# A convolution's newest tap and bias moved from VectorE to ScalarE

### What is the reference?

```python
xz = jnp.einsum('bld,ed->ble', x, in_proj_w)
xi, z = jnp.split(xz, 2, axis=-1)
xc = jnp.transpose(xi, (0, 2, 1))
xc = lax.conv_general_dilated(xc, conv_w, window_strides=(1,), padding=[(D_CONV - 1, 0)],
                              feature_group_count=D_INNER, dimension_numbers=('NCH', 'OIH', 'NCH'))
xc = xc + conv_b[None, :, None]
xc = _silu(jnp.transpose(xc, (0, 2, 1)))
x_dbl = jnp.einsum('bld,ed->ble', xc, x_proj_w)
...
delta = jax.nn.softplus(jnp.einsum('blr,dr->bld', dt, dt_proj_w) + dt_proj_b)
```

### What was edited?

After its copy, ScalarE makes a second pass over the same PSUM bank: it multiplies by the newest tap's weight, adds the bias and writes the result where VectorE's first instruction wrote it. Its signal moves to the second instruction. VectorE's first instruction and its wait for Silu go away, and the counts of the semaphore between its instructions go from three to two for each chunk.

```diff
                 for c in range(IC):
                     act.wait_ge(xi_mm, SEED + IC * b + c + 1)
                     act.wait_ge(conv_done, SEED + IC * (b - 1) + c + 1)
-                    nc.scalar.activation(xi[:, c, TAPS - 1:], bank[c % 2][:, :], ACT.Copy).then_inc(xi_out, 1)
+                    nc.scalar.activation(xi[:, c, TAPS - 1:], bank[c % 2][:, :], ACT.Copy)
+                    nc.scalar.activation(conv[:, c, :], bank[c % 2][:, :], ACT.Identity, bias=conv_b[:, c:c + 1],
+                                         scale=conv_w[:, c, TAPS - 1:TAPS]).then_inc(xi_out, 1)
...
             def convolve(b):
                 for c in range(IC):
                     dve.wait_ge(xi_out, SEED + IC * b + c + 1)
-                    dve.wait_ge(xc_done, SEED + IC * (b - 1) + c + 1)
-                    w = TAPS - 1
-                    nc.vector.tensor_scalar(conv[:, c, :], xi[:, c, w:w + L], conv_w[:, c, w:w + 1],
-                                            conv_b[:, c:c + 1], ALU.mult, ALU.add).then_inc(conv_st, 1)
                     for k in range(1, TAPS):
                         w = TAPS - 1 - k
-                        dve.wait_ge(conv_st, SEED + (TAPS - 1) * (IC * b + c) + k)
+                        if k > 1:
+                            dve.wait_ge(conv_st, SEED + (TAPS - 2) * (IC * b + c) + k - 1)
                         nc.vector.scalar_tensor_tensor(
                             conv[:, c, :], xi[:, c, w:w + L], conv_w[:, c, w:w + 1], conv[:, c, :], ALU.mult,
                             ALU.add).then_inc(conv_done if k == TAPS - 1 else conv_st, 1)
```

### What does the profiler show before the change?

How to read it: one execution, slowest core, us unless ns; L and a number is a source line. 1 busy time by engine, 2 the same in 40 slices (tenths; PEclk the granted TensorE clock), 3 DMA queues, 4 the chain that set the end, 5 groups by cost and what they waited for, 6 DMA issues and landing times.

```text
span 1346.4 us, 17207 instructions
## 1 busy us (share of the span) xinstructions
PE 1114.9 (83%) x5106; PEld 615.8 (46%) x5107; DVE 899.7 (67%) x1393; ACT 684.0 (51%) x1191; POOL 611.1 (45%) x335
## 2 busy tenths in 40 slices
PE   6655178887888788887999999999966999999990
PEld 2221023343333234344333434434446999999980
DVE  4888699999999999966766667666155223223225
ACT  3555446546555655633666565675622344344322
POOL 0122599899899899943405023000003333333322
PEclk9887599899899999997999999999986999999995
DMA  5100110300300110027335344320491111111105
GB/s 177 64 1 1 75 72 0 125 0 17 125 0 16 64 60 16 0 90 238 127 101 167 111 135 137 96 84 10 182 376 40 36 39 35 35 39 35 35 28 191
DMA packets 60773, 107.02 MB, mean 79 GB/s; under 512 B 11690, under 2 KB 40554, under 8 KB 58410
## 3 DMA queue, kind: packets, MB, share of 16 engines
q1 hardware_dynamic: 48474, 89.44, 19.7%
q0 software_dynamic: 3744, 10.23, 2.4%
q10 hardware_dynamic: 8504, 6.74, 1.6%
HBM read 84.10 MB, written 24.46 MB: 81 GB/s over the span
## 4 chain that ended last, share of the span: by engine, by line
PE 51%; issue 11%; DVE 11%; POOL 10%; DMA 2%; ACT 2%; ACTq 1%; DVEq 0%; POOLq 0%; SPq 0%
PE bank L1023 11%; PE bank L1034 10%; POOL arena L1353 8%; PE bank L840 5%; PE bank L853 4%; PE bank L828 4%; PE bank L744 4%; PE bank L842 4%; DVE arena L1555 3%; DVE arena L1513 3%; PE bank L811 2%; PE bank L795 2%; PE bank L867 1%; PE bank L921 1%; PE bank L720 1%
## 5 line engine op out<-in xcount | busy, mean ns | idle before, releaser
L1353 POOL TENSOR_TENSOR arena<-arena 128x1024 f32<-128x1024 f32 x128 | 297.4, 2355 | 2.9 <-POOL arena L1346 2.6
L1513 DVE TENSOR_TENSOR_SCAN arena<-bank,arena 128x1024 f32<-128x1024 f32 x128 | 291.4, 2285 | 9.1 <-ACT bank L1144 9.1
L744 PE MATMUL bank<-arena,cst 128*128 128x512 f32 x512 | 246.3, 615 | 0.4
L1590 DVE CUSTOM_DVE_ANT_0 arena<-bank,arena 128x512 bf16<-128x512 f32 x256 | 173.0, 689 | 93.4 <-PE bank L828 92.2
L1144 ACT ACTIVATE bank<-arena 128x511 f32 (+1 forms) x256 | 165.5, 680 | 135.6 <-DVE arena L1513 135.3
L1192 ACT ACTIVATE arena<-bank 128x512 f32<-128x512 f32 x256 | 150.9, 598 | 114.7 <-PE bank L842 101.3
L720 PE MATMUL bank<-arena,onehot 96*128 (+1 forms) x256 | 81.4, 401 | 108.0 <-DVE arena L1555 94.7
L1290 ACT ACTIVATE arena<-bank,arena 128x128 f32<-128x128 f32 x312 | 88.9, 367 | 142.1 <-PE bank L1023 142.1
L1023 PE MATMUL bank<-arena 128*128 128x128 f32 x1248 | 148.2, 278 | 0.0
L744 PEld LDWEIGHTS bank<-arena,cst 128*128 128x128 f32 x512 | 100.5, 197 | 99.5 <-issue 82.9
L1023 PEld LDWEIGHTS bank<-arena 128*128 128x128 f32 x1248 | 145.0, 195 | 0.1
(11 more groups left out here) (200 smaller groups left out, 1487.2 us busy)
## 6 DMA issues: line engine op xcount, KB each, us to landing
arena<-b_rows SPq DMA_DIRECT2D x16, 1024.0 KB, 4.7
arena<-in_we SPq DMA_DIRECT2D x16, 1024.0 KB, 13.2
arena<-oper SPq DMA_DIRECT2D x31, 448.0 KB, 5.3
oper<-arena SPq DMA_DIRECT2D x84, 128.0 KB, 1.9
arena<-in_mask SPq DMA_DIRECT2D x4, 1024.0 KB, 6.4
arena<-in_maskT SPq DMA_DIRECT2D x4, 1024.0 KB, 6.3
arena<-results SPq DMA_DIRECT2D x8, 512.0 KB, 7.4
arena<-inv_rows ACTq DMA_DIRECT2D x15, 256.0 KB
```

Of the source, the lines that this page charges most:

```text
L744: last = nc.tensor.matmul(ybank, ident, hs[:, u % RH, j, :], start=q == 0 and j == 0, stop=q == NQ - 1 and j == QN - 1)
L1353: nc.gpsimd.tensor_tensor(hs[:, u % RH], dx[:, c % 2:c % 2 + 1, :].broadcast_to([P, QN, L]), Ball[:, q * QN:(q + 1) * QN, :], ALU.mult).th ...
L1513: nc.vector.tensor_tensor_scan(h, banks[:, u % RA * QN * L:(u % RA + 1) * QN * L], h, 0.0, ALU.mult, ALU.add).then_inc(scan_done, 1)
L1590: nc.vector.tensor_tensor_reduce(junk[:, m % 2, :], bank[m % 2][:, :], mq[:, k // G % 2, t, :], -1.0, 3e38, ALU.add, ALU.min, negm[:, k % ...
```

### How long did it take before?

| | |
|---|---|
| time, median of 3 | 1348.72 us (1347.69 to 1353.29) |
| the profiled execution's own time | 1348.25 us |
| its span | 1346.4 us |
| TensorE matmuls busy | 1114.9 us (83%) |
| VectorE busy | 899.7 us (67%) |
| ScalarE busy | 684.0 us (51%) |
| GpSimd busy | 611.1 us (45%) |

### What did the forecast say?

VectorE was taken to end last in each preparation pass, with GpSimd setting its step behind the compare. Pass gains of 0.7 and 1.1, a loss of 0.7 and 1.2 us ahead made 2.3 us: 1346.4 us, range 1342 to 1350.

### Faster or slower?

The kernel needs nearly the same time, 0.3% less.

| | before | with the change |
|---|---|---|
| median time, 10 executions each | 1350.13 us | 1345.3 us (1343.16 to 1348.81) |
| ratio | | 0.997, 95% interval 0.996 to 0.9981 |

A forecast was written before the change was run, and what follows sets the result against it.

The forecast's parts named there:

- GpSimd sets the pass: Loop's second pass: the compare ends 1.1 us after GpSimd's long operation, so L1479 comes at 86.0 instead of 87.1.
- The way to the other side: Loop: last add still caught behind later GpSimd, three passes each 1.2 us longer, 1351 us; no separate chance given.
- ScalarE's price: Each loop pass: 16 more PSUM reads in all, about 0.6 us each; exponential and GpSimd start 1.0 us later.
- The third pass: Loop's third pass: loses about 0.7 us, as TensorE is late there.
- the forecast's own sum: Preparation: first pass gains 0.7, second 1.1, third loses 0.7, first convolution gains 1.2; together 2.3 us.
- The 0.7 us gained in the first pass: Loop's first pass: a gain of about 0.7 us, by the same sum as the second pass.
- the sum of the second: Loop's second pass: 83.9 + 1.0 + 1.1 = 86.0 instead of 87.1, 1.1 us gained.
- the other two terms: Gains of 1.1 us in the loop's second pass and some 1.2 us in the convolution ahead of the loop.
- The first convolution: Ahead of the loop: no GpSimd beside it, so the shorter convolution gains some 1.2 us.

### Why was the prediction right in its direction, and where its steps missed?

Forecast were 1346.4 us and a gain of 2.3 us; measured were 1345.3 us and 4.0 us (2.6 to 5.4). That the totals lie so near is in part luck: the three passes were forecast 1.1 us shorter and became 3.3 us shorter, and the stage ahead of them, forecast 1.2 us shorter, was 1.8 us longer in the profile.

**The main cause.** VectorE is the engine that ends last in a pass of the preparation loop (it goes from one pass into the next without a wait), and its way through the pass is its own work plus what it loses to GpSimd and to waiting. The change takes 2.25 us of own work from it in a pass. In the second pass, from VectorE's first instruction to its step behind the compare, the own work fell from 12.43 to 10.18 us; the convolution began 0.57 us later (6.13 in place of 5.56 us into the pass); and the loss grew by 0.51 us, from 5.70 to 6.21. Together the step comes 1.17 us earlier. The passes are 1.0 to 1.2 us shorter, 3.3 us in three (99.47 to 96.16).

The loss moved, and didn't shrink. Before, a multiply that takes 0.54 us alone took 2.12 beside GpSimd, and three adds that take 2.33 us took 6.45. With the change the convolution ends as GpSimd begins, all twelve adds take 9.04 us undisturbed, and then VectorE waits 2.46 us for the logarithm and its compare takes 4.97 us in place of 1.22. With GpSimd's operations cut down to one column the same change made the passes 0.9, 0.4 and 1.9 us longer: there VectorE no longer ended last, and its smaller load shortened nothing.

**GpSimd sets the pass.** The forecast said that the compare would stand beside GpSimd's operation in place of the adds and end 1.1 us after it. It took 4.97 us and ended 1.1 us after it; VectorE's next step came 22.52 us into the second pass where it was 23.69, a gain of 1.17 us where 1.1 were forecast. The way to the other side that it named, a last add still caught behind the later GpSimd, didn't come about, as the twelve adds end 0.35 us after GpSimd's first operation begins. GpSimd's end thus bounds what less work on VectorE can give: with the change VectorE already waits 2.46 us before its compare. The compare takes 1.22 us where GpSimd isn't running. The Trainium skill, SBUF — State Buffer, section "Who interferes with whom", says that VectorE and GpSimd share one pair of ports, that an instruction of VectorE with two inputs in SBUF contends for it with one of GpSimd that reads SBUF, and that in VectorE's two-port modes whichever issues first holds the pair for its whole instruction. The adds have two such inputs, and their 6.45 us in place of 2.33 agree. Whether the compare runs in such a mode no run here shows.

**ScalarE's price, under-sized.** Forecast was that GpSimd would start 1.0 us later. It started 1.35 us later (13.47 to 14.82 us into the second pass), as the new instruction takes 796 ns in the mean and not the 0.6 us of the copy. GpSimd's two operations, which now meet no adds, became 0.34 us shorter (7.04 to 6.70 us from start to end), and the two errors cancelled. The price itself is real: ScalarE's instruction put in alone made the three passes 2.1 us longer and the kernel by the ratio 5.5 us slower (median 1352.28 beside 1348.13 us). VectorE's smaller load alone, with the newest tap and the bias left out, made the passes 6.0 us shorter and the kernel by the ratio 7.5 us faster (median 1339.85 us). In the passes the two add up to a gain of 3.9 us, near the 3.3 us of the change: nearly half of what VectorE could give is paid back.

**The third pass, the step that failed.** The forecast took 0.7 us off the gain because TensorE was late in the third pass of the old trace, where two chunks' products took 5.13 us. In the trace of the change they took 3.70 us and the pass gained 1.1 us. The lateness was carried over as if it belonged to the third pass, and it doesn't. That a late TensorE costs the pass was right: with the change in the loop alone TensorE was late in the second pass (5.40 us, granted clock 0.67 between 69 and 72 us), and that pass took 33.68 us, 1.45 longer than with the whole change and 0.3 longer than before. The old convolution hid the same lateness: with the change ahead of the loop only, a second pass with products of 5.40 us took 33.32 us beside 33.39. TensorE had idled 3.32 us ahead of these products in the old third pass and idled 2.05 us there with the change, but the idle time alone doesn't tell: in second passes 2.89 us of it stood ahead of products of 3.70 us (before) and 2.93 us ahead of products of 5.40 us (the change in the loop alone). Why TensorE is late in one pass and not in another stays open.

Two sizes don't follow from the forecast's own sum either. The 0.7 us gained in the first pass and the 0.7 us lost in the third were said to come by the sum of the second, the end of GpSimd's long operation before plus 1.0 and 1.1 us. In the trace of before that operation ended at 51.32 and 118.80 us, and VectorE's step behind the compare began at 53.71 and 120.41. So the sum gives 53.4 and 120.9 us, 0.3 gained and 0.5 lost, and with the other two terms 2.1 us in all.

**The first convolution, a second failed step.** A gain of 1.2 us was forecast ahead of the loop, as no GpSimd stands in the way there. Silu of the last chunk did end 1.45 us earlier, but TensorE's projection of the four chunks decides when the stage ends. In the profiled execution it began 0.7 us later than before, ran for the most part at a granted clock of 0.50, 1.2 GHz, took 6.56 us where it had taken 5.45, and the stage became 1.8 us longer. In the kernel with the change and GpSimd's operations cut down, the same projection ran at full clock and took 3.73 us, and the stage 21.38 us, 1.7 shorter than before. With the change ahead of the loop alone the kernel took 1347.5 us beside 1348.13, which can't be told from no change.

**What stays open.** The parts made alone gave 0.5 us (ahead of the loop, between 2.2 gained and 0.9 lost) and 1.3 us (in the loop, between 2.7 gained and 0.1 lost), the whole 4.0 us. The intervals allow that they agree; how often TensorE's clock falls in these stages over many executions was not measured. The parts of the kernel behind the loop vary by 5 us from one profile to the next, more than the change is worth.

### What carries over to other kernels?

Where one engine shuts another out, count the held-up engine's path as its own work plus what the other takes from it. Moving an instruction out of the other's way is not yet a gain: here the compare came to stand where the adds had stood, and VectorE lost 6.21 us in the place of 5.70. What paid was the 2.25 us of own work that went, and it paid only while VectorE ended last; with GpSimd cut it didn't, and the same work saved nothing. Ask what the moved work delays: ScalarE's 0.8 us per chunk stood before the signal that starts TensorE, the exponential and then GpSimd, and cost 2.7 of the 6.0 us that VectorE's smaller load saved in the passes. A path that is made shorter hands over to another, here to one with TensorE on it. Lateness of TensorE that cost nothing before then shows, and it should be read from several executions before it is put into a sum.

### What did the runs show of the hardware?

TensorE's granted clock can differ between executions after what looks like the same work. After 3.4 us of idling behind the first products, the first projection ran at 0.50 in one execution and at 1.00 in another, 6.56 and 3.73 us in length. In the second pass, after 2.93 us of idling, it fell to 0.67 between 69 and 72 us in the kernel with the change in the loop alone; in the profile of before, after 2.89 us, it stayed at 1.00. The Trainium skill, TensorE: Matmul & The Clock Gate, section "What's actually happening", says that the moment of a change of clock isn't tied to the kernel's start, so that one kernel shows a different number of slow matmuls from run to run. The two levels and the variation are seen here; why one execution got the one and not the other was not settled.

VectorE's compare of 2048 elements on each partition, 1.22 us alone, took 4.73 to 5.28 us beside GpSimd, and GpSimd's long operation took 4.51 us beside the compare alone but 4.82 us beside three adds in the first pass of before.
